# Second expert layer of a Trainium2 transformer block: one buffer region per expert, routing in two halves, gates inside the shared-expert tiles

## The edit

- `xs2` gets a region of REGION = T + R rows for each expert, so a row's place is the expert's region plus its rank, whatever the other experts have. A last block of R empty rows (NO_ROWS) stands for unused tiles. A table `first_row` gives the first row of each of the 39 tiles; SP and POOL read it into a register for each routed tile (`value_load`).
- SP no longer fills `xs2` during the first layer, apart from the block at NO_ROWS. After `rt_done` 6 it writes 256 empty rows behind the last row of each expert: eight register reads and eight DMAs (`no_rows`), ahead of the load for shared tile 15.
- Choice, count, placing, weighing and scatter run in two halves: batches 0 and 1 with `rt_done` 4, batches 2 and 3 with `rt_done` 5; the table of tiles follows with `rt_done` 6. The softmax is replaced by one exponential for each token. The low parts of shared tile 8 stand behind the table on DVE.
- `batch_gates` goes. Two pairs are turned and gated inside each of the shared tiles 3 to 6, between the first product and the two halves of the second one. The counts stand in tiles 4 and 7.
- POOL scatters batch 0, then writes the rows of batch 3, scatters batch 1, waits for `rt_done` 5 and scatters the rest.
- In the first routing, one pair of scatter DMAs moves from attention step 17 to 16, and the load for tile 1 of the first layer from SP's step 17 to 16.

```diff
-S2 = G2 * R
+REGION = T + R
+NO_ROWS = E * REGION
+S2 = NO_ROWS + R
 # SP
+            def no_rows(first):
+                sp.dma_start(rows_at(xs2, first, RW), fill[:]).then_inc(filled[1], 16)
-                if s in (NP_ - 1, NP_ + 1):
-                    k = (s - NP_ + 1) // 2
+                if s in (NP_ - 1, NP_):
+                    k = s - NP_ + 1
             for n in range(E, 2 * E):
-                empty_slots(1, xs2, G2, n - E)
+                if n == E:
+                    no_rows(NO_ROWS)
...
             run_steps(sp, shared_step, 5, 6, GS - 4, GS - 4)
-            sp.wait_ge(rt_done, 4)
+            sp.wait_ge(rt_done, 6)
+            for e in range(E):
+                no_rows(sp.value_load(end_row[0:1, e:e + 1], min_val=e * REGION, max_val=e * REGION + T))
+
+            def x_tile(t, par):
+                first = sp.value_load(first_row[0:1, ds(t, 1)], min_val=0, max_val=NO_ROWS)
+                x_load(M2 + t, par, rows_at(xs2, first))
...
             sp.wait_ge(rows_out2, 16 * 2 * NT)
-            x_load(M2, 0, rows(xs2, 0))
+            sp.wait_ge(filled[1], 16 * (E + 1))
+            x_tile(0, 0)
 # PE
+            def turn(p):
+                pe.wait_ge(og_ready, p + 1)
+                half_turn(p, xn[p % 4], bank[7])
+            def late_turn_step(t, par, p):
+                x_turn(G1 + t + 1, 1 - par)
+                first_product(G1 + t, par, None, 0)
+                turn(p)
+                second_product(G1 + t - 1, 1 - par, None, 0, (0,))
+                gate2(p)
+                turn(p + 1)
+                second_product(G1 + t - 1, 1 - par, None, 0, (1,))
+                gate2(p + 1)
             shared_step(2, 0)
-            batch_gates(HB, 2)
-            shared_step(3, 1)
-            batch_gates(HB + 1, 3)
-            shared_step(4, 0)
-            shared_step(5, 1)
-            count_slots(4, ...)
-            run_steps(pe, shared_step, 6, 6, GS, GS)
+            late_turn_step(3, 1, HP)
+            x_turn(G1 + 5, 1)
+            pe.wait_ge(og_ready, HP + 3)
+            count_half(0)
+            first_product(G1 + 4, 0, None, 0)
+            pe.wait_ge(rt_taken, 4)
+            turn(HP + 2)
...
+            late_turn_step(5, 1, HP + 4)
+            late_turn_step(6, 0, HP + 6)
+            x_turn(G1 + 8, 0)
+            first_product(G1 + 7, 1, None, 0)
+            pe.wait_ge(og_ready, NP_ + 1)
+            count_half(1)
+            second_product(G1 + 6, 0, None, 0)
+            run_steps(pe, shared_step, 8, 8, GS, GS)
 # ACT
+            def second_exp(r):
+                act.wait_ge(rt_hot, 4 + r)
+                top = v32[:, 3, r * HT:(r + 1) * HT]
+                A_(top, top, ACT.Exp).then_inc(rt_exp, 1)
+            late_turn_step(3, 1, HP)
+            second_exp(0)
+            late_turn_step(4, 0, HP + 2)
 # DVE, order of the calls
             x_rest(G1 + 3, 1)
             gelu_rest(G1 + 2, 0)
+            v.wait_ge(og_ready, HP + 1)
+            top_two(0)
             shared_out_step(1, 1)
+            (add of batch 2) ; x2_stats(HB)
+            x2_normed(HB, 0) ; x2_normed(HB, 1)
+            x_rest(G1 + 4, 0)
+            x2_normed(HB, 2) ; x2_normed(HB, 3)
+            gelu_rest(G1 + 3, 1)
             shared_out_step(2, 0)
+            x_rest(G1 + 5, 1)
+            place_half(0) ; weigh_half(0)
+            gelu_rest(G1 + 4, 0)
             shared_out_step(3, 1)
+            (add of batch 3) ; x2_stats(HB + 1) ; the same pattern in tiles 5 and 6
...
+            x_rest(G1 + 8, 0) ; top_two(1) ; gelu_rest(G1 + 7, 1)
+            shared_out_step(6, 0)
+            place_half(1) ; weigh_half(1)
+            x_rest(G1 + 9, 1)
+            (table of tiles, 17 operations) .then_inc(rt_done, 1)
+            gelu_rest(G1 + 8, 0)
 # POOL
-            SCATTERS = {..., 16: (1, 1), 17: (1, 1)}
+            SCATTERS = {..., 16: (1, 2), 17: (1, 0)}
+            batch_rows(HB)
             for i in range(2):
                 pool.wait_ge(o_out[i], 48 * HP // 2)
+            pool.wait_ge(rt_done, 4)
+            scatter_rows(xs2, 0, TPB, rows_out2)
+            batch_rows(HB + 1)
+            scatter_rows(xs2, TPB, TPB, rows_out2)
+            pool.wait_ge(rt_done, 5)
+            scatter_rows(xs2, HT, HT, rows_out2)
```

More of the change, by code:

```diff
@@ L535, in routed_step @@
                 if below(t, G2 - 2):
[L536 removed]
+                    x_tile(t + 2, par)
                     routed_w1(t + 2, par)
@@ L735, in first_product, with second_product @@
                     last.then_inc(h_ps, 1)
[L737 to L743, removed]
+            def second_product(g, par, n, wb, rows=(0, 1)):
+                if 0 in rows:
+                    pe.wait_ge(h_low, 4 * g + 4)
+                    if n is not None:
+                        pe.wait_ge(w_low[1], 2 * n + 2)
+                    if known(g, 2):
+                        pe.wait_ge(y_ready, g - 1)
+                for u in rows:
                     last = product(bank[5 + par][:, u * D:(u + 1) * D],
@@ new lines, in _, with ej, place_half @@
+            flat = [a[:].rearrange("p k e j -> p (k e j)") for a in (TO, SCN)]
+            tot, seg = (flat[0][:, i * HT * E:(i + 1) * HT * E] for i in range(2))
+            scan, place2 = (flat[1][:, i * HT * E:(i + 1) * HT * E] for i in range(2))
+            count, (tiles, end, start, off) = (e8[:, 0, :], e8[:, 1, :]), (e8[:, i, :] for i in range(2, 6))
+            def ej(a):
+                return a.rearrange("p (e j) -> p e j", e=E)
+            def place_half(r):
+                at = slice(r * HT, (r + 1) * HT)
+                before, totals = (bank[7][:, i * HT * E:(i + 1) * HT * E].rearrange("p (j e) -> p j e", e=E) for i in range(2))
+                places = place2.rearrange("p (j e) -> p j e", e=E)
+                if r == 0:
+                    link(ve.memset(seg, 1.0))
+                    link(ve.memset(ej(seg)[:, :, 0:1], 0.0))
+                else:
+                    link(ve.tensor_tensor(off, iota_r[:], count[0], ALU.add))
+                v.wait_ge(rt_pos, 4 + r)
+                link(ve.tensor_copy(ej(tot), totals.rearrange("p j e -> p e j")))
+                link(ve.tensor_tensor_scan(scan, seg, tot, 0.0, ALU.mult, ALU.add))
+                link(ve.tensor_copy(count[r], ej(scan)[:, :, HT - 1]))
+                link(ve.tensor_tensor(scan, scan, tot, ALU.subtract))
+                ve.tensor_tensor(places, before, ej(scan).rearrange("p e j -> p j e"), ALU.add).then_inc(rt_taken, 1)
+                v.wait_ge(rt_taken, 4 + r)
+                if r:
+                    link(ve.tensor_tensor(count[1], count[1], count[0], ALU.add))
+                link(ve.tensor_tensor(places, places, te(off if r else iota_r[:], HT), ALU.add))
+                link(ve.tensor_tensor(POS[:, :, at], OH[:, :, at], places.unsqueeze(1).broadcast_to([P, 2, HT, E]), ALU.mult))
+                link(ve.tensor_reduce(pair(p1, at), POS[:, :, at], AX.X, ALU.add))
+                link(ve.tensor_copy(slots[:, :, at], pair(p1, at)))
@@ L1612, in _ @@
-            count, tiles, end, start, off = (e8[:, i, :] for i in range(5))
-            link(ve.tensor_copy(count, SCN[:, 0, :, NT - 1]))
-            link(ve.tensor_tensor(SCN[:, 0], SCN[:, 0], tot, ALU.subtract))
-            link(ve.tensor_tensor(POS[:, 0], pos, SCN[:, 0].rearrange("p e j -> p j e"), ALU.add))
+            v.wait_ge(c_tanh, 1)
+            v.wait_ge(x2_in[HB], 16)
+            link(ve.tensor_tensor(x2[HB % 2], x2[HB % 2], AR[:, HB * TPB:(HB + 1) * TPB, 0:D], ALU.add))
+            x2_stats(HB)
@@ L1842, in _, with batch_rows @@
             pool.wait_ge(added1, 32 * G1)
-            for b in range(HB, B):
+            def batch_rows(b):
                 for k in range(4):
```

238 lines of the change are left out of this document (117 added, 121 removed).

## What the kernel has to compute

```python
# x: (4, 1024, 256); ctx: (4, 77, 256)
a   = LN(cross_attention(LN(x), ctx)) + LN(x)
# first expert layer (8 experts, capacity 256 per batch and expert), then
x2  = x + tanh(moe1(a))
# second layer: no capacity, every token goes to its two best experts
xn   = LN(x2)
raw  = softmax(xn @ gate_w.T)              # 8 experts
g, i = top_k(raw, 2);  g = g / g.sum(-1)   # two weights per token
y    = sum_k g[k] * FFN[i[k]](xn)          # gelu, 256 -> 1024 -> 256
out  = x2 + y + shared_FFN(xn)
```

## Where the time went without the edit

| | us |
|---|---|
| median of 3 executions (lowest, highest) | 1364.41 (1363.63, 1364.98) |
| the profiled execution's own time | 1360.01 |
| its span in the trace | 1358.4 |
| PE busy | 1298.7 (96%) |
| DVE busy | 892.6 (66%) |
| ACT busy | 842.0 (62%) |
| POOL busy | 570.9 (42%) |

### Its profile

How to read it: one execution, slowest core, us unless ns; L and a number is a source line. 1 busy time by engine, 2 the same in 40 slices (tenths; PEclk the granted TensorE clock), 3 DMA queues, 4 the chain that set the end, 5 groups by cost and what they waited for, 6 DMA issues and landing times.

```text
span 1358.4 us, 28858 instructions
## 1 busy us (share of the span) xinstructions
PE 1298.7 (96%) x9996; PEld 1255.3 (92%) x9996; DVE 892.6 (66%) x1709; ACT 842.0 (62%) x1875; POOL 570.9 (42%) x489
## 2 busy tenths in 40 slices
PE   7899998899999899999979999799999999999997
PEld 5777777899999899999979999799999999999996
DVE  3556775575555567768685533277777888777884
ACT  6787776433443343444535655388888888888884
POOL 3433577247643333553442177213333333333334
PEclk9999999999999999999978999899999999999999
DMA  9332422466667867876543256367777777777774
GB/s 311 100 112 99 141 73 81 149 173 169 182 161 201 248 189 217 222 216 173 169 141 116 87 176 225 107 211 223 233 244 237 230 228 221 227 242 241 232 228 84
DMA packets 133870, 248.56 MB, mean 183 GB/s; under 512 B 18496, under 2 KB 111024, under 8 KB 119472
## 3 DMA queue, kind: packets, MB, share of 16 engines
q1 hardware_dynamic: 100752, 197.92, 43.1%
q0 software_dynamic: 32608, 49.70, 17.4%
q10 hardware_dynamic: 448, 0.17, 0.1%
HBM read 170.03 MB, written 73.52 MB: 179 GB/s over the span
## 4 chain that ended last, share of the span: by engine, by line
PE 74%; ACT 10%; POOL 6%; DMA 3%; issue 3%; DVE 2%; SPq 1%; POOLq 0%; ACTq 0%; DVEq 0%
PE bank L719 63%; ACT area L947 6%; POOL xs L1753 5%; PE bank L683 3%; PE bank L625 3%; DMA xr<-xs 1%; PE bank L760 1%; ACT area L940 1%; ACT AR L920 1%; ACT xt L927 1%; PE bank L571 1%; PE bank L615 1%; PE bank L672 1%; DMA mask<-in_mask 1%; PE bank L563 0%
## 5 line engine op out<-in xcount | busy, mean ns | idle before, releaser
L719 PE MATMUL bank<-x_h,w_h 128*128 128x256 f32 x1392 | 404.5, 291 | 1.3 <-DVE x_l L1322 0.7
L719 PE MATMUL bank<-x_h,w_l 128*128 128x256 f32 x1392 | 396.9, 285 | 0.0
L719 PE MATMUL bank<-x_l,w_h 128*128 128x256 f32 x1392 | 396.7, 285 | 0.0
L719 PE MATMUL bank<-w_h,h_h 128*128 128x256 f32 x1392 | 394.7, 284 | 0.0
L719 PE MATMUL bank<-w_l,h_h 128*128 128x256 f32 x1392 | 394.0, 283 | 0.0
L719 PE MATMUL bank<-w_h,h_l 128*128 128x256 f32 x1392 | 394.0, 283 | 0.0
L1317 DVE TENSOR_TENSOR w_l<-raw,w_h 128x1024 fp32r<-128x1024 f32 x224 | 264.9, 1237 | 18.5 <-ACT w_h L901 18.5
L719 PEld LDWEIGHTS bank<-x_h,w_h 128*128 128x128 f32 x1392 | 270.5, 194 | 1.8 <-DVE x_l L1322 1.0
L719 PEld LDWEIGHTS bank<-x_l,w_h 128*128 128x128 f32 x1392 | 270.4, 194 | 0.0
L719 PEld LDWEIGHTS bank<-x_h,w_l 128*128 128x128 f32 x1392 | 269.8, 194 | 0.0
L719 PEld LDWEIGHTS bank<-w_h,h_l 128*128 128x128 f32 x1392 | 267.3, 192 | 0.0
(11 more groups left out here) (227 smaller groups left out, 1700.7 us busy)
## 6 DMA issues: line engine op xcount, KB each, us to landing
raw<-in_W1b SPq DMA_DIRECT2D x39, 1024.0 KB
raw<-in_W2b SPq DMA_DIRECT2D x39, 1024.0 KB, 5.2
xr<-xs SPq DMA_DIRECT2D x71, 256.0 KB, 5.0
xs<-fill SPq DMA_DIRECT2D x26, 680.0 KB, 8.2
raw<-in_W1a SPq DMA_DIRECT2D x16, 1024.0 KB
raw<-in_W2a SPq DMA_DIRECT2D x16, 1024.0 KB, 5.8
b2b<-in_b SPq DMA_DIRECT2D x39, 128.0 KB, 4.5
X<-in_x SPq DMA_DIRECT2D x4, 1024.0 KB, 11.0
```

The source lines that it names most:

```text
L719: last = mm(dst, lhs(c, p), rhs(c, q), start=(c == 0 and n == 0), stop=(c == chunks - 1 and n == 2))
```

## Timing with the edit

Change in run time: -1.1%.

The changed kernel takes 1350.3 us in the median of 4 runs (1349.6 to 1351.74), the kernel before beside it 1364.7 (1363.63 to 1366.49). The ratio is 0.9889, 95% interval 0.9869 to 0.9908: faster by 14.4 us, where 11.0 were forecast.

The account below looks back on a forecast made before the run. PE was taken to bound the kernel, with gains only in its waits and low clock. Terms 5.3 + 2.8 + 2.9 = 11.0 us off the median 1364.4 gave 1353.4, range 1344.5 to 1361.5.

Parts of the forecast that it names:

- Fills: First expert layer near 470 us: without the xs2 fills the late rows' gap and clock loss go, 5.3 us back.
- Rival 2: The fills did not hold the load at 470; the loads alone fill the queue, 5.3 stay: 1358.7; chance 0.12.
- Gates inside the tiles: Shared tiles 3 to 9: 32.5 us of gate-block loss removed, 29.7 added by gating inside tiles, 2.8 back.
- the idle time of tile 3: PE idles 8.2 us in shared tile 3 until DVE has normalised batch 2's first pair; bounds 6 and 10.
- the case for which I had named 6: Lower bound of PE's idle time in tile 3: 6 us if the tile starts late because its own rows are late.
- tile 5: Shared tile 5: 3.4 us idle for batch 3's normalised rows plus 2.8 for pairs, 6.2 in all, no clock loss.
- rival 3: The clock is lost at each new gap; waits in tiles 5 and 7 cost 2.0 each too: 1357.4; chance 0.12.
- the 0.9 that I had put there: Shared tile 4: PE waits 0.9 us for ACT's copy of the turned rows, after the exponential's three table loads.
- Scatter and first routed tile: Tiles 14 and 15: 10.6 us of late-scatter loss goes, 7.7 comes from SP's eight reads and fills, 2.9 back.
- Rival 1: The rows of tile 15 are in time, so the 7.7 us loss vanishes: 1345.7; chance 0.15.
- Routed tiles: Routed stage: the register reads on SP and POOL are covered by existing waits, cost 0.
- rival 4: The register read lengthens each of 39 routed tiles by 0.6, 23.4 us slower in all: 1376.8; chance 0.08.

Follow-up runs that it names:

- second profile: The kernel before, unchanged, profiled once more: median 1365.36 us, ratio 1.0001; its profiled execution took 1364.02 where the first one took 1360.01.
- early_choice: Changed kernel with DVE's first-half choice of two ahead of shared tile 0's output and ACT's last logits copy ahead of its tanh: 1344.85 us, ratio 0.9858.

## Afterwards

### Why the prediction was right, point by point

**What bounds the kernel.** Right: of the 10.3 us between the two profiles, -12.1 lie in the steps of PE that had been named, +1.9 ahead of the first turn and -0.2 in all the rest; the routed stage kept its length (440.00 busy of 440.00).

**Fills, forecast 5.3.** 5.7 between the two profiles, 5.8 put back (5.0 by the ratios), 7.0 in the kernel before; the term was near its upper end, 5.7, and that end was too low, because the gap in the profiled execution was 1.6 smaller than in the second one. Rival 2 (the loads alone fill the queue) falls: with the fills behind it the load's issue takes 0.64.

**Gates inside the tiles, forecast 32.5 - 29.7 = 2.8.** Measured 32.54 - 30.67 = 1.87. By tile, us over 11.95:

| tile | forecast | measured | made of |
|---|---|---|---|
| 2 | 0 | 1.35 | rows of tile 4 late, 1.15 |
| 3 | 13.0 | 12.17 | 6.59 idle, pairs 3.0, clock 2.6 |
| 4 | 4.2 | 3.49 | pairs 3.0, count 0.5 |
| 5 | 6.2 | 8.14 | 3.68 idle, pairs 3.0, clock 1.5 |
| 6, 7 | 5.4 | 4.67 | pairs 3.0, wait 1.03, count 0.5 |
| 9 | 0.9 | 0.85 | DVE's table, 0.58 idle at 776.80 |

The clock's share is what is left of a step after its idle time, pairs and count. Tile 2 is a term that I had at nothing: the load of tile 4's rows goes out at 672.52 only, behind the store of tile 0 (667.80) and a residual load (672.11). No run puts the gate blocks back, so this term rests on the steps of the profiles and on the runs that move its parts.

The pairs' price (3.0 from the undisturbed 14.95; forecast 2.8) held, and so did the chain behind the idle time of tile 3. DVE:

```profile
667.08 0.69 DVE L1583 TENSOR_TENSOR y<-bank,y 128x512 f32<-128x512 f32 x1 [9.04 <-DMA y<-x2b]
...
674.50 0.28 DVE L1596 TENSOR_REDUCE v<-LG 128x16 f32<-128x128 f32 x1
...
678.86 2.28 DVE L1656 TENSOR_TENSOR raw<-raw,AR 128x2048 f32<-128x2048 f32 x1
...
687.57 2.34 DVE L1194 TENSOR_SCALAR xh<-raw,ln 128x256 f32<-128x256 f32 x4
```

From 674.50 the choice takes 3.8 us, the batch pass from 678.86 to 687.57 takes 8.71; forecast were 3.9 and 8.7. The rows are there 26.3 us after tile 2 opens, where the forecast had 26.2. The idle time is 6.59 and not 8.2 since PE itself came later: the rows of tile 4, turned at tile 3's head, were 1.15 late. That is close to the case for which I had named 6, though the rows were the next tile's. The term that was mis-sized is tile 5: the idle time was right (3.68 for 3.4), but I had left the clock alone after it, and it fell: the transposes at 725.09 take 1.09 instead of 0.60. Of rival 3, which charged the clock in tiles 5 and 7, half came true, 1.5 in tile 5 and nothing in tile 7.

At the exponentials ACT did better than I had it. Its timeline:

```profile
699.96 1.28 ACT L1132 ACT_TABLE_LOAD   x1
701.25 0.22 ACT L1132 ACTIVATE v<-v 128x16 f32<-128x16 f32 x1
...
702.20 1.28 ACT L1099 ACT_TABLE_LOAD   x1 [0.25 <-issue]
```

The exponential starts at 701.25, 0.01 after the end of its load, as in the earlier trace rows; and there are two loads around it, not three (around the second half's exponential, at 760.87, there are three). Tile 4 has 3.49 in all, of which nothing is left for them, so the 0.9 that I had put there was too much. The Trainium skill (ScalarE: Activation LUTs, What ACT_TABLE_LOAD costs) has about 2.66 us for a switch, load and drain; the trace shows the 1.28 of the load and no drain behind it.

**Scatter and first routed tile, forecast 10.6 - 7.7 = 2.9.** Measured 10.6 - 6.1 = 4.5. The scatter's row in the window from 700 to 820 us:

```profile
L1833 POOL DMA_INDIRECT xs<-AR,slots x64: 967/974/2963, 708.5 to 812.6; - x64
```

The last starts at 812.6 (forecast 815, before 857.4) and nobody waits for it. SP's stall was placed right: 13.2 us to the load's issue were forecast, 13.8 measured (824.28 to 838.07). Too large was the landing: PE goes on 2.9 us after the issue, where I had 4.8 because of 2.2 MB of fills ahead of it. Rival 1, that the rows of tile 15 are in time, falls by the 4.54 us wait, and by what spreading the fills gave. The term was mis-sized: 6.1 lost where 7.7 were forecast.

**Routed tiles, forecast 0.** Right; rival 4 needed 0.28 us a tile, and three reads in place of one cost 1.6 us in 440.

**The sum.** In the profiles: 5.7 + 1.9 + 4.5 = 12.1, less 1.9 at the start and with the small rest 10.3, for 11.0 forecast. Two misses stand against each other here: the gates gave 0.9 less than forecast, the end of the shared stage 1.6 more, so that the sum is nearer than its terms. In the medians 14.4: the base was a profile 4.4 below its median, and its smaller gap at 474 (1.6 less than in the second profile) made the fill term small. The rest of the 3.4 is not assigned: only profiled executions show their gaps.

### What to carry to other kernels

Work moved inside other work costs little itself; what decides is when its inputs are there. Follow that chain on every engine and ask, before a link is changed, what the next one will do: batch 3 earlier on DVE alone lost 2.4 us and gained 5.9 with POOL's order changed too; the choice moved alone gained, but a wait of 2.09 us for POOL's rows appeared behind it. In an in-order DMA queue, put big writes that nobody is waiting for behind the next load that somebody is waiting for, and spread them over steps that have slack. Where the removed loss is a gap that varies between executions, look at a second profile before pricing it.

### What the runs showed of the hardware that I had not expected

- Short waits cost clock, not only long ones. Idle 1.03 (751.24) cost none, the next step was 12.44, of which 0.5 was a count. Idle 2.09 (early_choice, 746.57) was followed by transposes of 1.11 and a step 1.8 over, 0.5 of it the count; idle 3.68, 4.54 and 6.59 were followed by about 1.5, 1.4 and 2.6 lost to the lower level, 1.2 GHz. That the length of the wait alone decides is not shown: the stretches ahead of these waits held different work, gates in some of them. A window behind the 6.59 shows the mean granted clock at 0.64:

```profile
688.00:696.00 8.00, 7.27 (x41) 7.21 (x42) 8.00 (x10) 0.78 (x2) 7.50 (x9) 0.64 0.39 133
```

- The issue of a 256 KB load takes SP 0.64 us or 2.91, depending on whether 1.36 MB of fills stand right before it (465.15 and 467.82 above); 2.2 MB of them issued 1.1 apart by register read, at 829.27, left the next load's issue at 0.47, and PE went on with its rows 2.9 after that issue.
